# Four gated layers on one core: the order of waits, and a new order of steps

### What does this kernel compute?

```python
x = x + tanh(g_xattn[0]) * L0_xattn(layernorm(x), ctx)    # 32 score heads of depth 8, differential
x = x + tanh(g_ffn[0])   * L0_ffn(layernorm(x))           # three cycles of a small gelu net
x = x + tanh(g_xattn[1]) * L1_xattn(ctx, layernorm(x))    # 8 heads of 64, 512 keys, mask
x = x + tanh(g_ffn[1])   * L1_ffn(layernorm(x))           # top 2 of 8 experts, 2 shared experts
x = x + tanh(g_xattn[2]) * L2_xattn(layernorm(x), ctx)    # 16 heads of 16
x = x + tanh(g_ffn[2])   * L2_ffn(layernorm(x))           # attention with 16 heads of 8, then top 2 of 8 experts
x = x + tanh(g_xattn[3]) * L3_xattn(layernorm(x), ctx)    # one head of 256
x = x + tanh(g_ffn[3])   * L3_ffn(layernorm(x))           # relu net of 1024, rounded to a float of 8 bits
```

### What does the change do?

There are two parts. In the first, waits are put in another order: TensorE waits for a step's operands before it waits for its banks, and for the banks from the last to the first; ScalarE waits first for the matmul that it reads. Some waits are dropped: the one for the selection matrices, except ahead of the first step that uses them, the one for `f2.xs` ahead of all but the first expert, and VectorE's wait for a matmul whose copy by ScalarE it waits for as well. In the second, the string `ORDER` is another one: the same steps in the same 24 lists, dealt out in another sequence.

```diff
 ORDER = (
-    "DAM11ADM11ADDAAMAAAA7AAAJAMAAAAAAAMA1AMMDAAM0M0M0M550M050M055M0M50M550M500MM550M0M550055MMM55CC5CCHHCCH0CHH2CCHHH0CH0CCH"
...
+    "DAM11ADM11ADDAAMAAAA7AAAJAMAAAAAAAMA1AMMAAMD0M0M0M550M050M055M0M550M50M50550MM50MMM05055M0M55CC5CCHHCCHHCH0CCHH2H0CH0CCH"
...
-            def take(step, s, u=0):
+            def take(step, s, u=0, *needs):
 
-                for last in BANKS[step, s, u][2]:
+                for need in needs:
+                    pe.wait_ge(*need)
+                for last in BANKS[step, s, u][2][::-1]:
                     pe.wait_ge(*after(READ[last[0]], READER.get(last[0], last[0]), *last[1:]))
                 return bank_of(step, s, u)
...
-                    w = take(st + "." + what, s, u)
-                    pe.wait_ge(*after("s_lo", st + "." + what[0], s))
-                    pe.wait_ge(s_select, 1)
+                    w = take(st + "." + what, s, u, after("s_lo", st + "." + what[0], s))
+                    if (st + "." + what, s, u) == FIRST_SPREAD:
+                        pe.wait_ge(s_select, 1)
...
-                    w = take(st + ".max", s, u)
-                    if u == 0:
-                        pe.wait_ge(*after("s_qsp", st + ".qs", s, 1))
-                        pe.wait_ge(*after("s_ksp", st + ".ks", s, 1))
+                    new = (after("s_qsp", st + ".qs", s, 1), after("s_ksp", st + ".ks", s, 1)) if u == 0 else ()
+                    w = take(st + ".max", s, u, *new)
...
-                    w = take(st + ".exp", s, u)
-                    if u == 0:
-                        pe.wait_ge(*after("s_qaug", st + ".shift", s, plan.shifts - 1))
+                    w = take(st + ".exp", s, u, *([after("s_qaug", st + ".shift", s, plan.shifts - 1)] if u == 0 else []))
...
+                pe.wait_ge(*after("s_P", st + ".exp", s, u))
                 if plan.item_starts(u) and i >= 2:
...
-                pe.wait_ge(*after("s_P", st + ".exp", s, u))
                 o = obank[i % 2]
...
+                    act.wait_ge(*after("s_uph", step, s, u))
                     if u:
                         full(act, "f2.down", s, u - 1)
-                    act.wait_ge(*after("s_uph", step, s, u))
...
-                    w = full(dve, st + "." + what, s)
+                    w = bank_of(st + "." + what, s)
                     dve.wait_ge(*after("s_hi", st + "." + what, s))
```

More of the change, by code:

```diff
@@ L237 @@
[L237 to L256, removed]
@@ new lines @@
+    "5C5CHNCCHNCCNHCCH0HC7NN0CHCHC0HC3H0H00C3C039090C089809C668C9CC8LCK663I8LCKL6I0CCKL0998IKLCI06KC98LKI86L0I69089C6JL8C6K0C"
+    "LK0LKKII0II000CF00F0F00F0C000CC0C00AC005C0C0C550C55C0C50CC5C55C0C0C0CCHCCHH0C070000000HC00H0CH0HH0H0C0A00C0C00J0055C0CCC"
+    "CCC0CC55C0CC550CCCCC55C5CB00CCCH0CCHHCCMHC0HHH0HGJH0C0CC4C7CG09CB4CCL8096K8BIC60L9KCIL8BK60CI9DL8KB06I9C8LBK10I691BC8160"
+    "L19AKAIBA8C60ML9DAA86DK0C0LAIAKJ0IDCM00AAD0AAA0M0CMCAA0C7CA0AAA1AA0AAM0C0MC0M0M550M0C0550050M55CM0M50M5CMM550M50MM050M55"
@@ new lines @@
+    "M0MCMMCC55CC5CHHCCH0CHHCC2HHCHC0HC0HHC0CHCH2HH06C06HH60EHC60002C0C00C0C0CI0II70C0IC0C0EC002C00ECC0CCC0C0C0CBJC0E0BCB0C50"
+    "BC000BC500550B055C0B0CCC5B0N0C50NCCN5CC7NHCNCHC5CHHCH0NCN0CCHHNC0C3HC3H0H0C033C009F090C88909C866986C6CCLCCKLILC86KCL09KL"
+    "K0IIIK980IC06896089L8986K66C0LICLC0K0I0KLCKILK00IIJC0FC00F00F000C0C00C00C05A0CC550C0C0C5C0C55CC555C0C0CCC0CHHH0C0070000C"
+    "00HC00HHC000HHHJA0C000C000005C5C0CCCCCC5CC55C0C0C5C0CCC55CC457C00C0C4C0CHH0CCHHCC1HH0HH0H1CGCCJ11CCG0C9ACCLA8MKCI6LA09KI"
@@ new lines @@
+    "AA8C0D6L9KCI8L0K69AA8IC6LA0K9AIA8A609CL8A6AKIA09CA8L6A0M9KAA8I60DC0LAD0KAI00CJDM07D0CM0MCAC0CMAC0C01CMM000M05M0M50M550M0"
+    "M055C0M55MMC500M0550M055M055M0CMMMCC55CC5CHHC7CHHCHCHC0HH0HC0CCHHCH02CCHC0HHHH602606HC60002C0C0C00C00IC0C0CI0EEIC0I0C2C0"
+    "00ECC0CCCJ0C0C0CBC0E0CB0BC50B00C0BC500550B505C0B0CC5C0B0N5C0NCCN5CCNHCCNHCHC5HCH0NNC0CCHHCN70C3HC3H0H30C009C0930089C8966"
+    "F0C8C9CCLC86LCKLKI86ICKLCI6K0JL099I80896K069I86CL80K9C686LCCKILC0LK0KLIIK0II0C00FF00F0C00C0000C0C000C50AC0C0C550C5C0C550"
@@ new lines @@
+    "CC55C5C70C0C0CHCCH00CHMHC0C0000H00C00HH000HH0C0J00C000MCA05C0CCCCCC0CC5C0C55C0C50C5CC55CC745C04CC0HCC00C0HHCCHCHH10HH0H1"
+    "CGCC1J1CCA09CGACCAL8KD0I69CLDAA86KI0C9L86AAKAI09C8L09K6CIL86AAKCID0LK9IAA8069AC8LA6AKI0D79AA860MCL0AA0KJI001C00DCMM0CMM0"
+    "CMC00AAACM0MC0C00050550M05M0M550M550M5C0MM5500M055M0M5502CMMCMMCC55CC50CHHCHHCCCHHCHH0HC00CCHCHHCCHHC0H6HH06260H6C0002C0"
+    "C0C00CI0CIC700IC0CIE00EC0000CCCC2CC0EC0C0C0CB0CB0BC0500JEB00CB5C050505BC05B00CC5C0BN05C0NCC5NCCHNCCH7NCC5HNCCH0CHNCN0HCC"
@@ new lines @@
+    "H3CH0HH30C300C0099F3C08890096C86C9CCCLCL68KKCLICKI6LI806K9LCI00KIL98690K889I0J6CL8C6986CKL60KLCLII0K0I0KIFCF0000F00C00C0"
+    "00C0CC0C00050050ACC55CC550C0CC5C55C0C0CCCCH0HCH00C070000C00H00HHC00HH0H0AC000C00C00055CJC0CCCCC05CC0CC5C055CCC5C57C4C5C0"
+    "4C00CHCC0C0HHCHCCHH10HH0H1CGC11CJCCA0CA9CC8L0K9IC68LK6C0IL9K8IMA06C9AGLAA8KI6CL0K9IAA8609DCL8AA6KAI09AACA8L6A09DAA8KC60I"
+    "0LMAA0AKID00JDD0CM7A0C01MMCM0A00MCCM00M0C5M0C0M550C050050M550M0M5MC5CMM50M50M055MMMCMM0C0C5555CC5CHHCCH0CHHCHCHH0HC00C7C"
@@ new lines @@
+    "HC2HHCCHHCH06HH02606JH6C0002C0C0C00C0ICIC00EIC0CI00E0CCC0CC02C0C0EC0C0C0CB0CB00B5C00CE0BB050C50505B0C5B00CC5C0B0NC50NCNC"
+    "5CNCHCC7NHC5CHNCCH0CHNCN0HC0C3HCHH0H30C009C3F0930C8089690C689C6CCLCCKL8KICLKC060ILILK9K88690I809I89068J6C66C98LKLC6ICLKC"
+    "K0LLI0KK0III00C0FF00F0C00000C0C0C00CA050C05C0C50C0C55C0C55CC55C0C0CC7CHC0HC00C0000000H0C0HHH0C0H0H0HA0CJ00C0000055CCC0CC"
+    "CCC0CC50CC5C055CCCC55C7C54C00CC04C0C0HMHCCHHCHC01HHH0H1CGCC11CCA0CAMJ9CC80LA69KACI8LKC60IL9AKCIGAA80L6K9AAI8A609ACALD8A6"
@@ new lines @@
+    "AK0I9CL8AK6AI09AC8L069DAA860KCA0ILA0KI0A0D0DCM70C0M1JMCMM0CC0C0DMM00M0C0M550M0055005C0M55C05MMCM5005M050MM55055MMCMM0MCC"
+    "55CC5CHHCCHH02CCHCHCHH0CH0C2HCHHCC0HHH0C606HH60H6C0002C0C007C0C0ICICI00ICE0C00CC0JC0C0CE20CC0EC0C0C0CB0CE0CB0BCB00500550"
+    "CCB0CCC50N5BC05CNC0HB05CNC0HBC0N5CN0HCC5H5CH0NN0C7CCHHCNC033CHH0H30C009CF03090C898906C8698CCJ6CL6CCKILCKLL8K6CI0LI09K8KC"
+    "L908I6I0K9I98660986C86L0CCKLILC0KK0LII0K0I0CFF0C0000FC0000C0CC0C000M050C550C55C0C0C5CC55C5C0C0CCCCHC7H0HCH00HA0CM000000C"
@@ new lines @@
+    "00HH000HH0C0A00JC000055CCC0C0CCCC0CC550CC55C0C55CC4CC57C401C0C0C0CHH0CCCHHCCHH0HH0H1C0CG9CCC11A86JCACC0ALK9AICL8K6AAIGC0"
+    "LDK9CI80L96KAA86C0IL9AKAIA80C69L8KI09C6AL86A09DAA8K607ACI0A0LAA0KAI0DJC0DM0DC0M1MCM0AA0M0MCM0CC0MC0M50M50005C0550M50M550"
+    "M5005M055C0M50M055MMC2MCMMMCC55CC5CH7HC0CHHCCHCHCHHC0HC0HH0CCH2HCC06HH0E6HH60H600C02C0CC00EJ0C00IEI0C0ICI0C0CC0ECC2000C0"
+    "CCC0C0C0CBC0CBCC0B000B5B005C00550C5B0CC5C0B0NC50NCCB05CH0NCHNCC5NCC7H5NCCH0HCNCN00HCCHHC3H0H3C030C03099008C980C98668696C"
@@ new lines @@
+    "CCCLLCKK8LIKC06II0L9K8J096I86C9CLKI0LK86CL9I0896C8CKLC6K00LKIILI00KI00CF0FF00F00C0000CC0CC0C0C00A05500C550CC0C55CC55C75C"
+    "0C00CCCHCCH00C00000HH00C00HH0C0HH0HA0C000JC000005C5C0CCCCCC055CC5C0C5C0C55CC47C5CC40C0C00C0CCHHCCH01HH0CC1HHH11H09CACACC"
+    "CAG86CACCL0K9IAJCLA86AAKAAIGCL0KMC9IL8096KI8069CL8AAKICLD06K9AA8609AIDC8L60K9IAA7860DC10LMAA0KIA0C0JDD0M00MCCMA0AM0M0MCC"
+    "MM00C0M50M5MMC0M0M550MM0C055055005055C0M055MMCMC0M55M0CC55CC5CHHCCHHCHCH0CHH0HC0CCHCH0HC2CHHC0HH670H2606H600C02C0C000CCI"
@@ new lines @@
+    "0C0EI0IC0I0C0C0JEC0200CECC0CCC0C0C0CBC0CB0CC0BC500E0B5C0B500CC5C0B50NC50BC0NC50B0H5CNC0HNCNC5CNCHCC5H0HCNNC0HCCH03CH7H0H"
+    "3C0J30CF009930C0896809C86C9CCL6CLCKK8CI8IL6LK06IK90C0I9L898K606IC806C99L88KL6CCK60LILCI0KLKIIK0I0FFC00000F00C000C0C0CC0C"
+    "0C0C00C550C05500C55CC55C5C0C07CCCHCHH0C00C00000H00HHC00C00HH0H0CJ000C0000055CC0CCCCCC5CC5C0C5CC50C0C5CC5C4C5CCCHC0CHCHHC"
+    "C00HHHHH0C0CG0CCC00CCC98L6K0IC98LK609CIL86KICL09K8C0ILK9CLI8660K980CI69L860J79KCI8L604K00IC00CG0C0CCC0C0C0C0CC0C"
@@ L633, in spread_attention @@
                 elif what == "shift":
-                    w = take(st + ".shift", s, u)
-                    pe.wait_ge(*after("s_mp", st + ".peak", s))
+                    w = take(st + ".shift", s, u, after("s_mp", st + ".peak", s))
                     filled(transpose_tokens(w, 4, lambda tt, j: mp[:, tt, (4 * u + j) * P:(4 * u + j + 1) * P]))
                 elif what == "exp":
-                    w = take(st + ".exp", s, u)
-                    if u == 0:
-                        pe.wait_ge(*after("s_qaug", st + ".shift", s, plan.shifts - 1))
+                    w = take(st + ".exp", s, u, *([after("s_qaug", st + ".shift", s, plan.shifts - 1)] if u == 0 else []))
                     for kt in range(TT):
@@ L652, in attention1 @@
                 if what in ("cT", "xT"):
-                    w = take("l1." + what, s)
+                    w = take("l1." + what, s, 0, after("s_xt", "l1.cln" if what == "cT" else "l1.ln", s))
                     pe.wait_ge(S["s_l1w"], 16 * (pass_of(s) + 1))
[L655 to L658, removed]
                     filled(transpose_features(w, qz[s][:, 0:2, :] if what == "cT" else xt[s]))
@@ L685, in attention1 @@
                 elif what == "exp":
-                    w = take("l1.exp", s, u)
```

(62 more changed lines are left out.)

40 lines of the change are left out of this document (4 added, 36 removed).

### What did one profiled run look like?

The page is one execution under the profiler, slowest core; times in us unless marked ns, Lnnn a source line. Parts: engine busy times, 40 slices in busy tenths (PEclk is TensorE's granted clock), DMA queues, the critical chain, the costliest instruction groups (busy, mean ns, idle before and its releaser), DMA issues.

```text
span 4454.2 us, 73894 instructions
## 1 busy us (share of the span) xinstructions
PE 4098.3 (92%) x28256; PEld 3191.7 (72%) x28256; DVE 2944.5 (66%) x7812; ACT 2054.1 (46%) x3424; POOL 91.8 (2%) x180
## 2 busy tenths in 40 slices
PE   7898998989989899898999989899899998989988
PEld 4675876758767596675966759667696676867768
DVE  7666686676766767666675666757667576675754
ACT  4534455443553535535355352653535534355332
POOL 0000000000000000000000000000000000000000
PEclk8998999999999899998999999999999998999989
DMA  2010510103101030010300103001130011200012
GB/s 100 1 46 11 199 58 1 46 29 124 39 12 43 20 133 30 15 41 29 124 30 15 41 30 124 29 15 41 38 115 29 15 41 48 105 29 15 31 67 90
DMA packets 51769, 228.06 MB, mean 51 GB/s; under 512 B 4832, under 2 KB 21216, under 8 KB 31584
## 3 DMA queue, kind: packets, MB, share of 16 engines
q1 hardware_dynamic: 51424, 223.33, 13.9%
HBM read 202.34 MB, written 20.97 MB: 50 GB/s over the span
## 4 chain that ended last, share of the span: by engine, by line
PE 75%; DVE 14%; ACT 7%; issue 4%; DMA 0%; DVEq 0%; SPq 0%; ACTq 0%
PE w L578 18%; PE w L588 13%; PE w L824 8%; PE w L834 8%; PE o L713 5%; DVE mx L1248 4%; PE o L706 4%; PE w L562 4%; PE w L571 3%; PE w L629 3%; PE w L681 2%; PE w L646 2%; PE w L616 2%; PE w L725 1%; DVE nt L1189 1%
## 5 line engine op out<-in xcount | busy, mean ns | idle before, releaser
L1248 DVE TENSOR_REDUCE mx<-w 128x4 f32<-128x1024 f32 x512 | 602.0, 1221 | 178.7 <-PE w L629 171.7
L925 ACT ACTIVATE oth<-w,res 128x256 f32<-128x256 f32 x656 | 277.6, 471 | 562.7 <-PE w L824 463.6
L578 PE MATMUL w<-xnT,stream 128*128 128x256 f32 x1792 | 413.3, 383 | 1.8 <-ACT xnT L917 1.1
L578 PEld LDWEIGHTS w<-xnT,stream 128*128 128x128 f32 x1792 | 339.4, 191 | 51.0 <-DVE mx L1248 1.3
L824 PE MATMUL w<-qodd,va_hi 128*128 128x256 f32 x2048 | 356.4, 290 | 8.3 <-DVE x L1217 2.3
L824 PEld LDWEIGHTS w<-qodd,va_hi 128*128 128x128 f32 x2048 | 294.1, 194 | 19.0 <-issue 7.1
L980 ACT ACTIVATE pt_spread<-w 128x1024 f32<-128x1024 f32 x256 | 256.9, 1028 | 107.6 <-PE w L646 106.2
L1217 DVE SCALAR_TENSOR_TENSOR x<-w,gate,x 128x256 f32<-128x256 f32 x512 | 223.4, 478 | 110.8 <-PE w L834 93.0
L1507 DVE TENSOR_REDUCE mx<-w 128x2 f32<-128x1024 f32 x128 | 155.5, 1225 | 204.6 <-PE w L683 204.3
L629 PE MATMUL w<-ksp,qsp 32*128 32x256 f32 (+1 forms) x2048 | 237.2, 354 | 57.9 <-DVE mx L1248 22.3
L646 PE MATMUL w<-qsp,ksp 32*128 32x256 f32 (+1 forms) x2048 | 215.4, 334 | 54.4 <-DVE qsp L1267 25.2
(11 more groups left out here) (268 smaller groups left out, 8352.9 us busy)
## 6 DMA issues: line engine op xcount, KB each, us to landing
stream_lo<-split SPq DMA_DIRECT2D x56, 1024.0 KB, 4.8
va_hi<-split SPq DMA_DIRECT2D x56, 1024.0 KB, 6.9
stream<-in_moe_dram SPq DMA_DIRECT2D x80, 384.0 KB, 3.1
stream<-in_resident_dram SPq DMA_DIRECT2D x8, 2048.0 KB, 8.5
raw<-in_moe_dram SPq DMA_DIRECT2D x8, 1024.0 KB, 7.0
split<-va_hi SPq DMA_DIRECT2D x8, 1024.0 KB, 9.2
split<-stream_lo SPq DMA_DIRECT2D x8, 1024.0 KB, 11.1
stream<-in_resident_dram SPq DMA_DIRECT2D x8, 1024.0 KB, 4.7
```

The lines of the kernel that those rows point to most:

```text
L578: mm = pe.matmul(w[:, col0 + j * T:col0 + j * T + T], weight[:, k, (m0 + j) * P:(m0 + j + 1) * P], act[:, k, :], start=(k == 0), stop=(k = ...
L925: h = act.activation(dst[:, c, :], w[:, c * T:(c + 1) * T], func, bias=bias[:, c:c + 1], **more)
L1248: dve.tensor_reduce(mx[s][:, :, 2 * v:2 * v + 2].rearrange("p t a -> p a t"), w[:, :].rearrange("p (a t k) -> p a t k", a=2, t=TT), AX_X, ...
```

### How fast was the old version?

| what | before |
|---|---|
| median of 3 runs | 4452.66 us (4442.44 to 4463.31) |
| profiled execution, its own time | 4455.96 us |
| its span | 4454.2 us |
| TensorE matmuls busy | 4098.3 us, 92% |
| TensorE weight loads busy | 3191.7 us, 72% |
| VectorE busy | 2944.5 us, 66% |
| ScalarE busy | 2054.1 us, 46% |
| mean granted clock | 0.953 |

### What was predicted before the run?

The prediction took TensorE to bound the kernel, with 355.9 us idle in a 4454.2 us span. Its sum was 4452.7 - 39 (new order) - 22 (waits) = about 4392 us, range 4325 to 4468.

### Faster or slower?

Change in run time: -1.7%.

| kernel | median us | ratio to before, 95% interval |
|---|---|---|
| before | 4453.0 (4442.44 to 4463.31) | |
| the whole change | 4379.43 (4372.85 to 4385.15) | 0.9834 (0.9808 to 0.9861) |

The kernel became 1.7% faster, 73.6 us. In the profiled executions the span went from 4454.2 to 4371.1 us, 83.1 us less, and the mean granted clock of TensorE from 0.953 to 0.969.

A forecast was written before the change was run, and what follows sets the result against it.

The forecast's parts named there:

- What bounds the kernel: TensorE, busy 4098.3 of 4454.2 us; with no work added or removed, only its 355.9 us idle can be won.
- The new order: Dense steps dealt between TensorE's score steps fill half of 78.0 us of waits in 103 places: minus 39 us.
- The waits: Waiting first for the last producer and dropping waits removes an eighth of about 178 us issue: minus 22 us.
- The way to the other side: Kept waits run after the blocking one, issue grows by a quarter, order wins nothing: about 4497 us; slower by over 0.5% 0.16.

### Why was the prediction right, and where it was not?

The prediction was 4392 us, with 4325 to 4468; measured were 4379.4 us, 73.6 us faster where 60.7 were forecast. Direction and sum held. The two terms of the sum did not: they were nearly the wrong way round, one too large and the other too small, and that the sum came out close is luck.

In what follows, a wait instruction is one that carries nothing but waits and stands ahead of the matmul or weight load of its step. A starved start is a start of a matmul after more than 50 ns of idle time that the trace ties to a semaphore's release.

- **What bounds the kernel.** TensorE, with 356 us of idle time and no work added or removed, so that only gaps could be won. Right as far as it went: idle time fell by 44.1 us. It missed that TensorE's busy time can fall too. The same 28256 matmuls took 39.0 us less, while the mean granted clock rose from 0.953 to 0.969. Matmuls that start at the upper level took 140.2 ns of busy time on average before and after; those that start at the lower one became fewer, 979 instead of 1835. Close to half of the gain in the profiled executions came through a number that the prediction didn't look at.
- **The new order, forecast at minus 39 us,** as half of the 78.0 us that TensorE stands before spreading heads and before the two score products. The new order alone gained 32 us (ratio 0.9922), and on top of the changed waits a quarter to a half of that (the whole change stands at 0.9819 to 0.9834, the changed waits alone at 0.9855). So alone its size was near, the mechanism was not: with the new order alone those waits went from 78.0 to 74.4 us, where 39 us were forecast to go, and idle time fell by only 9.5 us. What moved was the clock, to 0.962 to 0.969 against 0.949 to 0.954 of the kernel before beside it. The prediction also called each of these waits shorter than a microsecond on average; that holds for all of them together and not for those on the augmented queries (25.2 us in 20 places, 1.26 us each).
- **The waits, forecast at minus 22 us,** as an eighth of the chain's 178 us of issue. Mis-sized by a factor of three: the changed waits with the old order took 4395.9 us against 4460.0, minus 64 us, ratio 0.9855. It gave two reasons: that an engine which waits first for the last producer finds the other waits done, and that some waits are dropped. The dropped ones gave 0.4% alone (150 wait instructions fewer on TensorE and 164 on VectorE). Stating TensorE's waits in the other order, with exactly as many instructions as before, gave 1.1% alone: 4408.0 us against 4459.0.
- **The way to the other side, 4497 us,** said that the kept waits are now executed after the one that blocks, which would add to the issue time. The built program does the opposite. The wait that is stated first stands on the step's first matmul itself and the others on wait instructions ahead of it. So stating the last producer first puts the blocking wait where nothing comes after it.

The main cause of the outcome is where the blocking wait stands: with TensorE's waits put in the other order and nothing else changed, the kernel took 4408.0 us against 4459.0, 51 us less, where the whole change gave 73.6. Before, in 392 of 566 starved starts of TensorE one or two wait instructions still had to be passed after the release, and the matmul started 136 or 247 ns after it; after the change in 62 of 525, and the usual start is 44 ns after the release. The sum of these times fell from 66.0 to 28.4 us. One wait that was long met, stated ahead of all others in the changed kernel, pushed the blocking wait back onto a wait instruction and cost 43.6 us (with 1322 more instructions), more than half of the gain; in the profiled executions of the two, 53.3 us apart, 13.4 us are idle time and 39.9 us busy time of the same matmuls at a lower clock. So the shorter starts are the cause that was changed by an edit, and a part of what they gave stands in the profile as clock: with TensorE's waits reordered alone, 21.8 us less idle time and 22.5 us less busy time. That the clock rose because of the shorter gaps is argued and not shown.

What the profile of before had shown: the weight loads of the spread matmuls, which place the split heads for the scores, had 62.6 us of "issue" (idle time with no releaser named) in 93 places, and the copies that they wait for in one place with 1.1 us, while the matmuls behind these loads name the copies for 30.5 us. A producer that the matmul's row names and the row of its weight load does not means that the wait stands on an instruction ahead of the load.

### What carries over to other kernels?

Where a step waits for several things, find out which of its waits the built program puts on the working instruction, and see that it is the one that is met last; each wait instruction behind the release delayed a starved start of TensorE by about 100 ns here (44, 136 and 247 ns with none, one and two). In the profile, look for idle time called "issue" ahead of a weight load whose operand has a producer. In a kernel that TensorE bounds, compare the granted clock and the busy time for equal work before reading idle time alone: here the two fell together, by 44.1 and 39.0 us. And look at the trace of an experiment even where its time comes out as expected, as the terms of the sum may be others.

### What did the hardware show that was not expected?

- From a semaphore's release to the start on TensorE: 44 ns with the wait on the weight load, 136 ns with one wait instruction in between, 247 ns with two. On ScalarE 24 and 84 ns, on VectorE 23, 93 and 191 ns (medians in the kernel before).
- The granted clock fell to its lower level right behind a stretch in which TensorE was busy for 10.35 of 13.80 us, with single waits of 2.13 and 1.32 us. A kernel in which TensorE is busy for 92% of the span spent 420 of 4454 us at the lower level, and 270 of 4371 us after the change.
- The new order of steps costs some 20 us of TensorE's busy time at equal clock (an estimate; 3926 to 3933 us in four traces with the old order, 3952 to 3955 us in four with the new one). Its gain is in what it takes off the time at the lower clock.
- The two parts of the change gave 1.45% and 0.78% alone and 1.7 to 1.8% together, by the medians less than their sum.
